# x in a second, transposed layout for tiles 3 to 15, the token means through DRAM, and new orders of work

**Profiler page.** The page is one execution under the profiler, slowest core; times in us unless marked ns, Lnnn a source line. Parts: engine busy times, 40 slices in busy tenths (PEclk is TensorE's granted clock), DMA queues, the critical chain, the costliest instruction groups (busy, mean ns, idle before and its releaser), DMA issues.

```text
span 464.3 us, 6732 instructions
## 1 busy us (share of the span) xinstructions
PE 445.7 (96%) x2220; PEld 375.3 (81%) x2220; DVE 351.0 (76%) x898; ACT 275.2 (59%) x378; POOL 66.3 (14%) x151
## 2 busy tenths in 40 slices
PE   6999989899999999999999999999999999998894
PEld 4878877788888888888888888888888888886783
DVE  5958888988795878567777777777777757778775
ACT  5879767777548283665546656564765656476110
POOL 1300001011211110111102011110111111020124
PEclk9999999999999999999999999999999999999999
DMA  8960000000202010020100202001010100111002
GB/s 338 406 236 1 1 23 2 0 25 0 71 0 68 2 48 22 1 70 0 43 27 2 68 2 68 2 23 47 1 70 0 47 0 23 25 46 47 1 0 92
DMA packets 10250, 22.58 MB, mean 49 GB/s; under 512 B 1153, under 2 KB 1153, under 8 KB 10209
## 3 DMA queue, kind: packets, MB, share of 16 engines
q1 hardware_dynamic: 10208, 22.10, 13.5%
HBM read 17.90 MB, written 4.19 MB: 48 GB/s over the span
## 4 chain that ended last, share of the span: by engine, by line
PE 79%; DVE 8%; DMA 3%; ACT 2%; SPq 2%; DVEq 2%; issue 2%; POOL 1%; POOLq 0%; ACTq 0%
PE ps_gate L1107 7%; PE ps_down L1107 7%; PE ps_gate L1108 7%; PE ps_gate L1110 7%; PE ps_down L1110 7%; PE ps_down L1108 7%; PE ps_up L1107 7%; PE ps_up L1108 7%; PE ps_up L1110 7%; DMA weights_low<-w_lin_t_dram 3%; PE ps_gate L1162 3%; PE ps_lin L1107 2%; PE ps_lin L1108 2%; PE ps_lin L1110 2%; SPq L285 2%; ACT signs L436 2%
## 5 line engine op out<-in xcount | busy, mean ns | idle before, releaser
L436 ACT ACTIVATE signs<-mag,thr 128x1383 int8<-128x1383 f32 x112 | 162.4, 1450 | 81.8 <-DVE thr L689 73.9
L1107 PE MATMUL ps_gate<-gate_hi,xT_hi 128*128 128x512 f32 x180 | 66.8, 371 | 2.8 <-DVE gate_lo L638 2.8
L1107 PE MATMUL ps_up<-up_hi,xT_hi 128*128 128x512 f32 x180 | 68.8, 382 | 0.0
L1107 PE MATMUL ps_down<-down_hi,mT_hi 128*128 128x512 f32 (+1 forms) x165 | 67.2, 407 | 1.4 <-DVE xT_lo L638 1.4
L1108 PE MATMUL ps_gate<-gate_lo,xT_hi 128*128 128x512 f32 x180 | 66.4, 370 | 0.0
L1108 PE MATMUL ps_up<-up_lo,xT_hi 128*128 128x512 f32 x180 | 66.4, 370 | 0.0
L1110 PE MATMUL ps_down<-down_hi,mT_lo 128*128 128x512 f32 (+1 forms) x165 | 64.6, 391 | 0.0
L1108 PE MATMUL ps_down<-down_lo,mT_hi 128*128 128x512 f32 (+1 forms) x165 | 64.4, 390 | 0.0
L424 ACT ACTIVATE gated<-ps_gate,ln_in_rstd 128x1376 f32<-128x1376 f32 x16 | 22.5, 1409 | 55.7 <-PE ps_gate L1110 55.7
L1110 PE MATMUL ps_up<-up_hi,xT_lo 128*128 128x512 f32 x180 | 46.9, 369 | 0.0
L1110 PE MATMUL ps_gate<-gate_hi,xT_lo 128*128 128x512 f32 x180 | 46.8, 368 | 0.0
(11 more groups left out here) (170 smaller groups left out, 783.3 us busy)
## 6 DMA issues: line engine op xcount, KB each, us to landing
x_in<-x_dram SPq DMA_DIRECT2D x16, 256.0 KB, 3.0
x_res<-x_dram SPq DMA_DIRECT2D x14, 256.0 KB, 2.6
out_dram<-x_res SPq DMA_DIRECT2D x14, 256.0 KB, 2.0
weights_low<-w_gate_t_dram SPq DMA_DIRECT2D x4, 688.0 KB, 5.9
weights_low<-w_up_t_dram SPq DMA_DIRECT2D x4, 688.0 KB, 10.8
weights_low<-w_down_t_dram SPq DMA_DIRECT2D x5, 512.0 KB, 14.0
weights_low<-w_lin_t_dram SPq DMA_DIRECT2D x1, 1024.0 KB, 14.3
mag<-x_dram SPq DMA_DIRECT2D x2, 256.0 KB, 2.7
```

Source lines behind the costliest of these rows:

```text
L436: nc.scalar.activation(signs[:, :], mag[:, n % 2, 0:INNER + PADS], ACT.Sign, bias=thr[:, :], scale=-1.0, accum_out=signed[:, :]).then_inc( ...
L1107: nc.tensor.matmul(dst, lhs_hi, rhs_hi, start=first, stop=False)
```

**Starting point.**

| what | before |
|---|---|
| median of 3 runs (us) | 467.4 |
| lowest, highest (us) | 465.32, 468.44 |
| profiled execution, its own time (us) | 466.08 |
| profiled execution, span (us) | 464.3 |
| PE matmul busy (us, share) | 445.7 (96%) |
| VectorE busy (us, share) | 351.0 (76%) |
| ScalarE busy (us, share) | 275.2 (59%) |
| GpSimd busy (us, share) | 66.3 (14%) |
| granted TensorE clock, mean | 0.998 |

**Computes.**

```python
def attn(x, w_gate, w_up, w_down):
    s = silu(x @ w_gate.T)                       # inner width 1376
    s = s with the k = 688 entries smallest in |s| of each token set to 0
    return (s * (x @ w_up.T)) @ w_down.T

x = x + _layernorm(attn(_layernorm(x), ...))
x = x + _layernorm(x @ (weight * scale per 128x128 block).T)
```

**Change tried.** The host passes x a second time as `x_t`, in which each 128x512 tile holds, for its four chunks, the columns along the partitions and the tokens along the free axis. For tiles 3 to 15 that layout is loaded into `x_rows`. The token means, which the statistics give one to a partition, are stored to DRAM (`mean_rows`), read back with every partition receiving all 128 of them (`mean_wide`), and subtracted on VectorE (`centre_rows`). ScalarE and VectorE split the result into the high and the low part from SBUF. `x_hat` and the TensorE transposes `xT` stay for tiles 0 to 2 alone. x in its first layout is still loaded for the statistics. The order of work is new on TensorE, VectorE, ScalarE and GpSimd, in the first seven tiles, in the loop and at the end. Lines of "..." mark what is left out: the declarations of semaphores and the written-out orders of the first seven tiles, but for TensorE's beginning.

```diff
     x_tiles = x.rearrange("(n p) h -> n p h", p=P)
+    x_t_tiles = x_t.rearrange("(n p) h -> n p h", p=P)
+    mean_rows = nc.dram_tensor("mean_rows", (TILES, P), F32, kind="Internal").ap()
...
         x_in = sb("x_in", [P, 2, H], F32)
+        x_rows = sb("x_rows", [P, H], F32)
+        mean_wide = sb("mean_wide", [P, P], F32)
...
         PRIOR = TILES - 1
+        ACROSS = range(3, TILES)
+
+        def across_before(n):
+            return min(max(n - ACROSS[0], 0), len(ACROSS))
...
+            def load_x_rows(n):
+                wait(sp, xT_lo_ready, n)
+                sp.dma_start(x_rows[:, :], x_t_tiles[n]).then_inc(x_rows_loaded, 16)
+
+            def store_mean(n):
+                sp.wait_ge(ln_in.taken, n + 1)
+                sp.dma_start(mean_rows[n].rearrange("(p o) -> p o", o=1), ln_in.mean(n)).then_inc(mean_stored, 16)
+
+            def spread_mean(n):
+                wait(sp, rows_centred, across_before(n))
+                sp.wait_ge(mean_stored, 16 * across_before(n + 1))
+                sp.dma_start(mean_wide[:, :], mean_rows[n].rearrange("(o k) -> o k", o=1).to_broadcast([P, P])
+                             ).then_inc(mean_spread, 16)
...
             for i in range(2, TILES):
+                if i + 1 in ACROSS:
+                    store_mean(i + 1)
                 if i + 2 < TILES:
-                    sp.wait_ge(xT_done, i + 1)
+                    if i in ACROSS:
+                        sp.wait_ge(ln_in.taken, i + 1)
+                    else:
+                        sp.wait_ge(xT_done, i + 1)
                     load_x_in(i + 2)
+                if i + 1 in ACROSS:
+                    load_x_rows(i + 1)
+                    spread_mean(i + 1)
                 if i >= 4:
                     store(i - 4)
...
             def xT_high(n):
-                act.wait_ge(xT_done, n + 1)
-                high_part(xT_bufs(n)[0][:, :], xT_bank(n)).then_inc(xT_hi_ready, 1)
+                if n in ACROSS:
+                    act.wait_ge(rows_centred, across_before(n + 1))
+                    act.wait_ge(up_done, n)
+                    high_part(xT_bufs(n)[0][:, :], x_rows[:, :]).then_inc(xT_hi_ready, 1)
+                else:
+                    act.wait_ge(xT_done, n + 1)
+                    high_part(xT_bufs(n)[0][:, :], xT_bank(n)).then_inc(xT_hi_ready, 1)
...
+            def centre_rows(n):
+                dve.wait_ge(mean_spread, 16 * across_before(n + 1))
+                dve.wait_ge(x_rows_loaded, 16 * across_before(n + 1))
+                rows = x_rows[:, :].rearrange("p (c k) -> p c k", k=P)
+                V.tensor_tensor(rows, rows, mean_wide[:, :].unsqueeze(1).to_broadcast([P, KC, P]),
+                                ALU.subtract).then_inc(rows_centred, 1)
...
-                low_part(lo[:, :], xT_bank(n), hi[:, :]).then_inc(xT_lo_ready, 1)
+                whole = x_rows[:, :] if n in ACROSS else xT_bank(n)
+                low_part(lo[:, :], whole, hi[:, :]).then_inc(xT_lo_ready, 1)
...
             for i in range(7, TILES - 1):
                 settle(i - 1)
                 down_stats(i - 3)
+                start_threshold(i)
+                centre_down(i - 3)
                 linear_stats(i - 4)
+                mT_low(i - 2, 0)
                 if i + 2 < TILES:
                     stats_in(i + 2)
-                start_threshold(i)
-                centre_down(i - 3)
+                linear_norm(i - 4)
+                move_threshold(i, 0)
                 first_residual(i - 3)
-                mT_low(i - 2, 0)
                 mT_low(i - 2, 1)
-                move_threshold(i, 0)
                 second_centre(i - 3)
-                if i + 2 < TILES:
-                    x_hat(i + 2)
+                move_threshold(i, 1)
                 make_product(i)
-                move_threshold(i, 1)
-                linear_norm(i - 4)
-                middle_stats(i - 3)
+                move_threshold(i, 2)
                 mT_low(i - 2, 2)
                 x2T_low(i - 3)
-                move_threshold(i, 2)
+                move_threshold(i, 3)
                 hand_over(i - 1)
                 xT_low(i + 1)
-                move_threshold(i, 3)
+                move_threshold(i, 4)
+                middle_stats(i - 3)
                 keep(i - 1)
-                move_threshold(i, 4)
+                if i + 2 < TILES:
+                    centre_rows(i + 2)
                 move_threshold(i, 5)
                 largest_below(i)
...
             gate(0, 0)
             gate(0, 1)
             gate(0, 2)
+            xT(1)
             gate(0, 3)
             up(0, 0)
-            up(0, 1)
-            xT(1)
-            up(0, 2)
-            up(0, 3)
             pe.wait_ge(silu_ready, 1)
             gate(1, 0)
             gate(1, 1)
+            up(0, 1)
+            up(0, 2)
+            up(0, 3)
             xT(2)
             gate(1, 2)
-            gate(1, 3)
             pe.wait_ge(product_ready, 1)
             up(1, 0)
             up(1, 1)
...
                 up(i, 0)
                 pe.wait_ge(silu_ready, i + 1)
                 mT(i - 2, 0)
+                mT(i - 2, 1)
+                mT(i - 2, 2)
                 up(i, 1)
-                mT(i - 2, 1)
                 up(i, 2)
                 up(i, 3)
-                mT(i - 2, 2)
                 pe.wait_ge(down_read, i - 2)
                 down(i - 2, 0)
-                pe.wait_ge(product_ready, i + 1)
-                flag(i - 1)
-                xT(i + 1)
                 pe.wait_ge(lin_read, i - 3)
                 x2T(i - 3)
                 down(i - 2, 1)
+                pe.wait_ge(product_ready, i + 1)
+                flag(i - 1)
                 down(i - 2, 2)
                 linear(i - 3)
...
             mT(TILES - 3, 0)
             up(TILES - 1, 1)
+            pe.wait_ge(lin_read, TILES - 4)
+            x2T(TILES - 4)
+            up(TILES - 1, 2)
             mT(TILES - 3, 1)
-            pe.wait_ge(lin_read, TILES - 4)
-            flag(TILES - 2)
-            up(TILES - 1, 2)
             up(TILES - 1, 3)
             mT(TILES - 3, 2)
-            pe.wait_ge(flag_read, TILES - 1)
-            x2T(TILES - 4)
             pe.wait_ge(down_read, TILES - 3)
             down(TILES - 3, 0)
+            pe.wait_ge(x2T_lo_ready, TILES - 3)
+            flag(TILES - 2)
+            down(TILES - 3, 1)
+            down(TILES - 3, 2)
             pe.wait_ge(product_ready, TILES)
             mT(TILES - 2, 0)
-            down(TILES - 3, 1)
+            linear(TILES - 4)
+            pe.wait_ge(lin_read, TILES - 3)
             mT(TILES - 2, 1)
-            down(TILES - 3, 2)
+            pe.wait_ge(flag_read, TILES - 1)
+            x2T(TILES - 3)
+            down(TILES - 2, 0)
             mT(TILES - 2, 2)
-            down(TILES - 2, 0)
-            pe.wait_ge(x2T_lo_ready, TILES - 3)
+            linear(TILES - 3)
             flag(TILES - 1)
             down(TILES - 2, 1)
+            down(TILES - 2, 2)
+            pe.wait_ge(lin_read, TILES - 2)
             mT(TILES - 1, 0)
-            down(TILES - 2, 2)
             mT(TILES - 1, 1)
             mT(TILES - 1, 2)
-            pe.wait_ge(flag_read, TILES)
-            x2T(TILES - 3)
             pe.wait_ge(down_read, TILES - 2)
             down(TILES - 1, 0)
             down(TILES - 1, 1)
+            x2T(TILES - 2)
             down(TILES - 1, 2)
-            x2T(TILES - 2)
-            linear(TILES - 4)
-            linear(TILES - 3)
+            linear(TILES - 2)
+            pe.wait_ge(flag_read, TILES)
             last_x2T(0)
             pe.wait_ge(down_read, TILES)
             last_x2T(1)
-            linear(TILES - 2)
             last_linear(0)
             last_linear(1)
...
-                   dynamic_dma_scratch_size=4096)
+                   dynamic_dma_scratch_size=1024)
...
+    tiles, chunks = arrays["x"].shape[0] // P, arrays["x"].shape[1] // P
+    arrays["x_t"] = np.ascontiguousarray(arrays["x"].reshape(tiles, P, chunks, P).transpose(0, 3, 2, 1)
+                                         ).reshape(arrays["x"].shape)
```

More of the change, by code:

```diff
@@ L27, in sandwich_kernel @@
 def sandwich_kernel(nc: bass.Bass, x: bass.AP, w_gate_t: bass.AP, w_up_t: bass.AP, w_down_t: bass.AP,
-                    w_lin_t: bass.AP, lin_scale_t: bass.AP, out: bass.AP):
+                    w_lin_t: bass.AP, lin_scale_t: bass.AP, x_t: bass.AP, out: bass.AP):
     TOKENS, H = x.shape
@@ L462, in _ @@
             up_high(1)
+            xT_high(1)
             up_high(2)
@@ L465, in _ @@
             magnitude(0)
+            down_high(0)
+            count(0, 0)
             up_high(3)
-            count(0, 0)
-            xT_high(1)
             count(0, 1)
+            down_high(1)
             count(0, 2)
-            down_high(0)
+            down_high(2)
             count(0, 3)
+            down_high(3)
             xT_high(2)
-            down_high(1)
             count(0, 4)
+            lin_high(0)
             count(0, 5)
```

(312 more changed lines are left out.)

134 lines of the change are left out of this document (63 added, 71 removed).

**Estimate beforehand.** TensorE was taken to bound the kernel in the middle of the run. The sum was 467.4 - 5.6 (transposes) - 1.8 (last stretch) - 1.0 (first 90 us) = 459.0 us, between 454.0 and 465.5.

**Effect.** The kernel now needs 6.4% more time.

The changed kernel takes 497.43 us (median of 4 runs, 494.74 to 499.39) against 467.92 us before: the ratio is 1.064, with a 95% interval of 1.061 to 1.068. It is 29.5 us slower. The profiled execution took 499.39 us, with a span of 497.6 us.

What follows compares the result with a forecast made beforehand.

Steps and rivals of the forecast that it cites:

- What bounds the kernel: Middle of the run: TensorE bounds; work added on VectorE, ScalarE or DMA costs nothing until one makes TensorE wait.
- The transposes removed, 5.6 us: TensorE, tiles 3 to 15: 13 sets of four transposes leave, 0.43 us a set, saving 5.6 us.
- less waiting in the first 90 us: Start of the run: less waiting in the first 90 us was estimated to save 1 us.
- each near 3 us: Means' store and read back through DRAM, one behind the other, each near 3 us; a load lands after 3.0 us.
- perhaps a microsecond per tile and TensorE not at all: Row fetch after the single buffer frees: VectorE waits perhaps a microsecond per tile, TensorE not at all.
- the strongest way to the other side: Means' trip stalls VectorE 2 us or more per tile, TensorE about 1 us in 13 tiles: 472 us; slower by over 1% 0.07.
- The last stretch, forecast 1.8 us shorter: Last 34 us, 7.2 idle on TensorE: linear products of tiles 12 and 13 move into idle time, saving 1.8 us.

**Why the prediction was wrong.**

The main cause of the slowdown is the store of the token means to DRAM: 128 pieces of four bytes that lie side by side took 9.9 us to land, from a late place on the one queue, and VectorE waited 52.8 us in ten of thirteen tiles for what came out of it. With the store and the read back left out (zeros subtracted in place of the means) the kernel took 464.2 us in place of 497.4; with all of it kept and only the store issued ahead of an output store, 464.0 us; with the place and the waits kept, but each mean stored 512 bytes from the next (what is read back is then part of x, and zeros are subtracted), 465.1 us. Either remedy removes the loss, so it takes both, a slow store and a place that leaves it no time.

**What bounds the kernel.** The prediction said that only TensorE's time counts in the middle as long as no other engine makes it wait. That held as a rule, and it is the condition that failed.

**The transposes removed, 5.6 us.** This was right in mechanism and nearly in size. Between the silus of tiles 8 and 15 a tile takes 27.4 us before and 27.0 without the trip; the difference of 0.37 us would be 4.8 us over thirteen tiles, an estimate, where the forecast had 0.43 a tile and 5.6 us. The last tile's silu starts at 400.23 us, before at 407.24: 7.0 us earlier, of which the forecast had these 5.6 and 1.0 for less waiting in the first 90 us.

**The step that failed: the trip was priced as "each near 3 us" and the wait at "perhaps a microsecond per tile and TensorE not at all".** The 3 us came from a 256 KB load of 128 rows of 2 KB. The read back kept to it (3.3 us), the store did not (9.9 us). The store's place was not priced at all. The prediction looked at when the single row buffer comes free, but in the changed kernel the store of the means follows, in program order on the queue, an output store that waits for GpSimd. In the middle of the run it went out 4.7 us after the means were known; at tile 6 it went out 32 us after (known at 96.9, stored at 128.95), VectorE waited 8.9 us and TensorE then stood still for 7.0 us; at tile 7, stored at 166.24, they waited 11.9 and 9.3. The prediction had named the wait for the trip as the strongest way to the other side, with 2 us or more on VectorE and 1 us on TensorE per tile and 472 us in all. That had the mechanism and too small a size: VectorE waited 20.7 us in those two tiles and 32.1 in eight others. Against the kernel without the trip, the silu of tile 15 comes 34.1 us later; 20.1 of them are lost between the silus of tiles 5 and 7, and 13.6 over the eight tiles behind, 1.7 a tile.

**What was not foreseen: the slow store also delays its neighbours.** The x_in load, issued behind it, took 10.4 us in place of 3.0, the rows' load 6.1. In a kernel that makes the trip and never waits for the means, the time was still 481.5 us, and VectorE waited 31.8 us for the rows. With the pieces 512 bytes apart and the means again not waited for, it was 464.5 us (one run) and the loads took 3.1 and 2.7. So about half of the 33 us (17.2) does not need anyone to wait for the means; it comes from the queue behind the slow store. In the changed kernel the two overlap, as VectorE's one wait is for whichever lands last.

**The clock.** The two long gaps of TensorE cost more than themselves. Its granted clock was 0.50 in the 5 us behind the 7.0 us gap, which is 1.2 of 2.4 GHz, and matmuls in the chain of waits stand 0.43 us apart there, against 0.23 elsewhere:

```profile
145.35 0.77 PE ps_down L1153
146.11 0.43 PE ps_down L1154
...
151.37 0.23 PE ps_down L1153
```

```profile
145.00:150.00 5.00, 4.65 (x11) 3.72 (x12) 4.60 (x15) 2.49 (x3) 0.80 (x2) 0.50 0.00 0
```

**The last stretch, forecast 1.8 us shorter.** It became about 6 us longer, the second step that failed, with the wrong sign. The prediction counted idle time of TensorE there as room for the linear products of tiles 12 and 13. Busy times from the last silu to the end of the span, before and in the changed kernel (columns: us, PE, PEld, DVE, ACT, POOL, granted clock, DMA share, GB/s):

```profile
407.24:464.30 57.06, 47.62 (x234) 38.59 (x232) 42.70 (x98) 20.03 (x31) 12.57 (x28) 0.98 0.10 38
```

```profile
434.33:497.60 63.27, 49.79 (x234) 39.41 (x232) 43.72 (x100) 20.27 (x31) 15.62 (x29) 0.95 0.09 34
```

The same 234 matmuls are in both. TensorE is busy 2.2 us longer and idle 4.0 us longer, so the moved products did not fill idle time; the order made more of it. TensorE's waits for other engines in the stretch add up to 8.0 us in place of 2.7, the longest being 3.1 us behind the linear product of tile 12, for VectorE to normalise that product before the next transposes are issued. With the old order behind the loop on all engines, and the store of the means issued early, the stretch took 57.1 us, and the kernel 457.1 us against 467.2 before; with the new order and the same early store it took 63.5 us. A low clock comes on top in some runs but is not the reason: with the early store the granted clock fell to 0.50 in the 5 us behind the 3.1 us wait, and in the changed kernel it stayed at 1.00 there, and the stretch is as long in both. Which of the waits, or which of the four engines' orders, makes the difference is not shown, since the four orders were put back together.

**How near 459.0 us was.** It is 38 us from the change as it was written. The 457.1 us of the kernel with both parts mended lies near it partly by luck: the forecast held 1.8 us from the last stretch that no run gave, and in that kernel the last silu comes 9.2 us earlier than before (398.04), where the forecast had 6.6. Where the other 2.6 us come from is not shown.

**Why the small store is slow.** Shown is that the spacing decides: 9.9 us side by side in the changed kernel, 7.6 in the version that differs from the spaced one in nothing but the spacing and the source of the read back, and 2.5 with 512 bytes from each piece to the next. No spacing between the two was tried. The spacing changes neither the number of packets on the queue nor the bytes, but the time that the packets take. For that pair, packets, MB and share of the 16 engines' span, side by side (span 475.2 us) and spaced (462.6 us):

```profile
q1 hardware_dynamic: 15824, 26.37, 23.5%
```

```profile
q1 hardware_dynamic: 15824, 26.37, 17.0%
```

By the Trainium skill, "DMA: Bandwidth & Descriptors", section "Specifications", transfers below 512 bytes are done as read-modify-write. Both stores here are of four-byte pieces, so that by itself does not tell 2.5 us from 9.9. That pieces which fall into the same 512 bytes must take their turns would fit both numbers, but it is a guess: no run here shows the mechanism. The Trainium skill, the same page, section "Anatomy of one DMA — SWDGE (gpsimd) path", puts the fixed cost of a transfer that GpSimd issues at about 2.0 us, most of it the wait for the write's receipt. The stores here are issued from SyncE's queue; the spaced one's 2.5 us is near that figure, and for the dense one the measured 9.9 us decides.

**What to carry to other kernels.**

Price a small transfer by a small transfer: the bytes say nothing, and a store that gathers one number from each partition into adjacent addresses has to be measured, spaced out, or given the ten microseconds that it took here. On a queue that is issued in program order, follow each new transfer past every wait that stands ahead of it, above all that of an output store, and do so for the first tiles by themselves: there the store was 32 us late, in the middle 4.7. And judge a change of several parts by its parts: here a useful part (the last silu 7.0 us earlier once the trip was gone) was hidden by two bad ones.

**What the runs showed of the hardware that was not expected.**

- A store of 128 four-byte pieces, one from each partition, to DRAM lands after 9.9 us (median; 7.6 to 8.1 in the variants) into adjacent addresses, and after 2.5 us into addresses 512 bytes apart.
- While the dense store is under way, a 256 KB load issued 0.5 us behind it lands after 10.4 us; behind the spaced store after 3.1 us.
- In the stretch behind a gap of 7.0 us, TensorE's granted clock was 0.50 for 5 us. Behind one and the same wait of 3.1 us it was 0.50 for 5 us in one version and 1.00 in another.
